# Row norms of phase 1 from the variance on GpSimd, and the split of the expert weights at another place in the order

## The chip, the cores and the metric

The kernel runs on one core of one Trainium2 chip. The metric is the device time of one execution in microseconds. The engines are called PE (TensorE), DVE (VectorE), ACT (ScalarE), POOL (GpSimd) and SP (SyncE, which here only issues DMAs).

## The reference, cut to what matters

Eight sequences of 1024 tokens with 128 features pass through a frequency-domain attention layer, a layer norm, a mixture of experts, and a second layer norm. The change lies in what leads from the first layer norm to the routing, and in how the expert weights are brought in.

```python
def _layernorm(x, axis=-1, eps=1e-05):
    m = jnp.mean(x, axis=axis, keepdims=True)
    v = jnp.var(x, axis=axis, keepdims=True)
    return (x - m) / jnp.sqrt(v + eps)
...
xs = x.reshape(T, D)
d2 = jnp.sum(xs * xs, axis=-1, keepdims=True) + jnp.sum(centroid * centroid, axis=-1)[None, :] - 2.0 * (xs @ centroid.T)
dist = jnp.sqrt(jnp.maximum(d2, 1e-12))
w, sel = jax.lax.top_k(dist, K)
...
x = _layernorm(x + _L0_attn_ref(x, ...), axis=-1)
x = _layernorm(x + _L0_ffn_ref(x, ...), axis=-1)
```

The term `sum(xs * xs)` is the squared norm of a row that has just been normalized. For such a row it equals 128 times the variance times the square of the reciprocal standard deviation.

## The kernel before

Phase 1 treats one sequence per block, in a software pipeline of ten steps, t = 0 to 9. Each engine has its own hand-written order within a step, and the steps overlap three blocks: part X of step t starts block t (Fourier matmuls, projections, scores, softmax, causal convolution, and the loading of expert t's weights), part Y carries block t - 1 (attention output, pointwise products, inverse transform, residual, statistics of the layer norm), and part T carries block t - 2 (normalized rows, their transposes, the products with the centroids). Steps 0, 1 and 2 are written out, steps 3 to 7 are a hardware loop, and steps 8 and 9 have no part X. Phase 2 then routes and runs the experts.

The parts that the change touches, in the order in which each engine has them in a step:

- ACT copies PSUM results out in turn: PT (L506), XF (L512), OT (L518), QB (L530), kT (L534), VB (L539). Then it writes the eight tiles of normalized rows `x1s` (L548), `Vs` (L555), the first `x1T` (L498), two exponentials (L562), two GELUs (L571), eight squares of `x1s` with their row sums (L575, which fill `sq`), the two rounded copies of expert t's weights (L580 and L581, semaphore `whi_done`), and at the end `gtan`, `gate` and `xln`.
- POOL subtracts the last row from the loaded weights (L744, `wsub_done`), normalizes the softmax (L749, twice), then runs three Newton iterations for the reciprocal standard deviation (L754 to L760) with `ya` and `nmr` (L762, L764), and then the weights' low parts, the loaded weight minus its rounded copy (L769 for 684 columns, L772 for 384, `wlo_done`).
- DVE builds XL (L646), convolves the real half (L627 and six L630), scales VT (L658), starts the convolution of the imaginary half (L627 and one L630), takes the maximum and difference of the first half of the scores (L668, L672), runs two more convolution taps (L630), does the second half of the scores (L668, L672), runs the last three taps (L630), combines AL (L680), and goes on with sums, residual and statistics.
- PE runs without choice of its own: among others DFT (L357), PT products (L365), projections (L375 to L391), pointwise products (L402, after kT), scores (L409, L411), VT and x1s transposes (L420, L337), output projection (L432), then, after AL, L441, L443 and the inverse transform (L452, L453), the centroid products (L459) and the transposes of Pb (L347).
- SP issues, per step, `xt` (L290), six weight loads into `st` and `stl` (L298 to L304) after `whi_done` and `wlo_done` of the step before, then, after `x1s`, the store of the rows (L308) and `xres` (L313).

Of the kernel before, what the change touches and what calls it, by code (L numbers as in the profile page):

```python
# [7 lines left out]
P = 128  # L8
B, SEQ, D = 8, 1024, 128
# [8 lines left out]
TB = SEQ // P  # L18
NT = B * TB
LT = NC * LOW  # L20
E, HF, TOPK = 8, 342, 2
# [129 lines left out]
def phase1(nc, g):  # L151
# [13 lines left out]
    with ctx:  # L165
# [58 lines left out]
        c15 = sb("c15", [P, TB])  # L224
        c0 = sb("c0", [P, TB])
        nmr = sb("nmr", [P, TB])
        xsq = sb("xsq", [P, TB, D])
        st = sb("st", [P, 2 * HF + 3 * D])
        stl = sb("stl", [P, 2 * HF])
        st2 = st[0:HG + 1, 2 * HF:2 * HF + 3 * D].rearrange("p (k d) -> p k d", k=3)  # L230
# [234 lines left out]
        def _(act):  # L465
# [27 lines left out]
            def step(t, X, Y, T):  # L493
# [47 lines left out]
                if T:  # L541

                    act.wait_ge(s["rstd_done"], t - 1)
                    act.wait_ge(s["t_done"], 2 * (t - 2))
                    act.wait_ge(s["rows_out"], 16 * (t - 2))
                    act.wait_ge(s["sq_done"], TB * (t - 2))
                    for j in range(TB):
                        nc.scalar.activation(x1s[:, j, :], xres[:, j, :], ACT.Identity, bias=nmr[:, j:j + 1], scale=y0[:, j:j + 1]).then_inc(s["x1_done"], 1)  # L548
                if Y:

                    for h in range(2):
                        act.wait_ge(s["vt_done"], 2 * (t - 1) + h + 1)
                        if T:
                            act.wait_ge(s["z_done"], 2 * (t - 1))
                        nc.scalar.activation(Vs[:, 4 * h:4 * h + 4, :].rearrange("p j d -> p (j d)"), ps[:, 2 + h, :], ACT.Copy).then_inc(s["vs_ev"], 1)  # L555
# [9 lines left out]
                if X:  # L565

                    for i, (y, n) in enumerate(((YR, HR), (YI, HI))):
# [1 line left out]
                        if Y:  # L569
                            act.wait_ge(s["pw_done"], 2 * t)  # L570
                        nc.scalar.activation(G[:, i, :, 0:2 * n], y[:, :, :].rearrange("p (j c) f -> p j (c f)", c=2), ACT.Gelu).then_inc(s["gelu_done"], 1)  # L571
                if T:
                    act.wait_ge(s["x1_done"], TB * (t - 1))
                    for j in range(TB):
                        nc.scalar.activation(xsq[:, j, :], x1s[:, j, :], ACT.Square, accum_out=sq[:, bass.ds((t - 2) * TB + j, 1)]).then_inc(s["sq_done"], 1)  # L575
                if X:

                    act.wait_ge(s["wsub_done"], t + 1)
                    e = bass.ds(t, 1)
                    nc.scalar.activation(wts[:, e, 0:2 * HF].rearrange("p a h -> p (a h)"), st[:, 0:2 * HF], ACT.Copy).then_inc(s["whi_done"], 1)  # L580
                    nc.scalar.activation(wts[0:HG + 1, e, W2:WE].rearrange("p a (k w d) -> p (a k) w d", k=3, w=2)[:, :, 0, :], st2[:, :, :],  # L581
                                         ACT.Copy).then_inc(s["whi_done"], 1)

                    act.wait_ge(s["xln_done"], t + 1)
                    nc.scalar.activation(gtan[:, :], ps[:, 6, P:P + NC], ACT.Tanh, scale=0.5 / C).then_inc(s["tan_done"], 1)
                    act.wait_ge(s["tan_done"], t + 1)
                    if Y:
                        act.wait_ge(s["vg_done"], 2 * t)
                    nc.scalar.activation(gate[:, :], gtan[:, :], ACT.Copy, bias=0.5, scale=0.5).then_inc(s["gate_done"], 1)
                    act.wait_ge(s["xln_done"], t + 1)  # L590
                    if Y:
                        act.wait_ge(s["al_done"], t)
                    else:
                        act.wait_ge(s["prep_al"], 2)
                    nc.scalar.activation(xln[:, :], ps[:, 6, 2 * P:3 * P], ACT.Copy, scale=al[:, 0:1]).then_inc(s["xln_ev"], 1)
# [4 lines left out]
        def _(dve):  # L600
# [35 lines left out]
            def step(t, X, Y, T):  # L636
# [52 lines left out]
                if Y:  # L689

                    dve.wait_ge(s["xres_in"], 16 * t)
                    if T:
                        dve.wait_ge(s["x1_done"], TB * (t - 1))
                    for h in range(2):
                        dve.wait_ge(s["z_done"], 2 * (t - 1) + h + 1)
                        xr = xres[:, 4 * h:4 * h + 4, :].rearrange("p j d -> p (j d)")
                        v.scalar_tensor_tensor(out=xr, in0=xr, scalar=2.0, in1=ps[:, 2 + h, :], op0=ALU.mult, op1=ALU.add).then_inc(s["zs_done"], 1)
                    for j in range(TB):
                        if j % 4 == 0:
                            dve.wait_ge(s["zs_done"], 2 * (t - 1) + j // 4 + 1)  # L700
                        v.bn_stats(bn[:, j, :], xres[:, j, :]).then_inc(s["bn_done"], 1)
                    dve.wait_ge(s["bn_done"], TB * t)
                    dve.sem_inc(s["bn_seen"], 1)
                    for j in range(TB):
                        v.bn_aggr(mv[:, j, :], bn[:, j, :]).then_inc(s["mv_done"], 1)

                    dve.wait_ge(s["mv_done"], TB * t)
                    v.tensor_scalar(vh[:, :], mv[:, :, 1], EPS, None, ALU.add).then_inc(s["seed_done"], 1)
                    dve.wait_ge(s["seed_done"], 4 * (t - 1) + 1)
                    v.tensor_scalar(ya[:, :].bitcast(I32), vh[:, :].bitcast(I32), 1, None, ALU.arith_shift_right).then_inc(s["seed_done"], 1)  # L710
                    dve.wait_ge(s["seed_done"], 4 * (t - 1) + 2)
                    v.tensor_scalar(y0[:, :].bitcast(I32), ya[:, :].bitcast(I32), -1, MAGIC, ALU.mult, ALU.add).then_inc(s["seed_done"], 1)
                    v.tensor_scalar(vh[:, :], vh[:, :], 0.5, None, ALU.mult).then_inc(s["seed_done"], 1)
                if T and not Y:

                    dve.wait_ge(s["lg_ev"], B - 1)
                    dve.wait_ge(s["sq_done"], TB * (B - 1))
                    links = [0]

                    def link(ins):  # L720
                        links[0] += 1
                        ins.then_inc(s["top_two"], 1)
                        dve.wait_ge(s["top_two"], links[0])

                    top_two(nc, g, 0, (B - 1) * TB, link)
# [8 lines left out]
        def _(pool):  # L734
            v = nc.gpsimd
            v.memset(c0[:, :], 0.0)
            v.memset(c15[:, :], 1.5).then_inc(s["c15_done"], 1)
            pool.wait_ge(s["c15_done"], 1)

            def step(t, X, Y, T):  # L740
                if X:

                    pool.wait_ge(s["w_in"], 96 * (t + 1))
                    v.tensor_tensor(st[:, 0:2 * HF], st[:, 0:2 * HF], stl[:, :], ALU.subtract).then_inc(s["wsub_done"], 1)  # L744
                    for i in range(2):
                        pool.wait_ge(s["rec_done"], 2 * t + i + 1)
                        if Y:
# [2 lines left out]
                if Y:  # L750

                    pool.wait_ge(s["seed_done"], 4 * t)
                    for n in range(3):
                        v.tensor_tensor(ya[:, :], y0[:, :], y0[:, :], ALU.mult).then_inc(s["newton"], 1)  # L754
                        pool.wait_ge(s["newton"], 13 * (t - 1) + 4 * n + 1)
                        v.tensor_tensor(yb[:, :], ya[:, :], vh[:, :], ALU.mult).then_inc(s["newton"], 1)
                        pool.wait_ge(s["newton"], 13 * (t - 1) + 4 * n + 2)
                        v.tensor_tensor(yb[:, :], c15[:, :], yb[:, :], ALU.subtract).then_inc(s["newton"], 1)
                        pool.wait_ge(s["newton"], 13 * (t - 1) + 4 * n + 3)
                        ins = v.tensor_tensor(y0[:, :], y0[:, :], yb[:, :], ALU.mult).then_inc(s["newton"], 1)  # L760
                        pool.wait_ge(s["newton"], 13 * (t - 1) + 4 * n + 4)
                    v.tensor_tensor(ya[:, :], mv[:, :, 0], y0[:, :], ALU.mult).then_inc(s["newton"], 1)  # L762
                    pool.wait_ge(s["newton"], 13 * t)
                    v.tensor_tensor(nmr[:, :], c0[:, :], ya[:, :], ALU.subtract).then_inc(s["rstd_done"], 1)  # L764
                if X:

                    pool.wait_ge(s["whi_done"], 2 * (t + 1))
                    e = bass.ds(t, 1)
                    v.tensor_tensor(wts[:, e, 2 * HF:4 * HF].rearrange("p a h -> p (a h)"), st[:, 0:2 * HF],  # L769
                                    wts[:, e, 0:2 * HF].rearrange("p a h -> p (a h)").bitcast(F32), ALU.subtract).then_inc(s["wlo_done"], 1)  # L770
                    w2 = wts[0:HG + 1, e, W2:WE].rearrange("p a (k w d) -> p (a k) w d", k=3, w=2)
                    v.tensor_tensor(w2[:, :, 1, :], st2[:, :, :], w2[:, :, 0, :].bitcast(F32), ALU.subtract).then_inc(s["wlo_done"], 1)  # L772

            steps(pool, step)

# [626 lines left out]
```

## Time and profile before

| | |
|---|---|
| median of 3 runs | 670.14 us (669.39 to 672.36) |
| profiled execution, its own time | 669.25 us |
| span in its profile | 667.4 us |
| PE busy | 550.8 us (83%) |
| DVE busy | 502.3 us (75%) |
| ACT busy | 374.2 us (56%) |
| POOL busy | 310.5 us (47%) |

The span is what the profile records from the first to the last instruction; the execution's own time holds 1.85 us more around it. Phase 1 is about the first 262 us of the span, routing lies between it and 320.9 us, and the experts fill the rest. A row of the timeline gives start, duration, engine, line, operation, output and input with shapes, how many instructions were merged, and in brackets how long the engine had been idle before it and what ended that idle time.

### The profile page before, as it was taken

To read this page: it belongs to the slowest core of one execution; us is meant where nothing else is said; L and a number is where in the kernel's file an instruction comes from. 1 tells how busy PE (TensorE), PEld (TensorE's weight loads), DVE (VectorE), ACT (ScalarE), POOL (GpSimd) and SP (SyncE) were. 2 spreads that over 40 slices of the span, in tenths; PEclk is the share of its full clock that TensorE was granted. 3 is DMA by queue.
4 is the path that set the end of the run, shared out by engine and by line. 5 is a ranking of instruction groups with operands and counts; after the bars stand their busy time and mean duration, and the time that the engine had idled before them with its cause. 6 is when DMAs were issued, how large, how long until landed. Compare 5 with 4: busy or idle time off the path is not lost.

```text
span 667.4 us, 14125 instructions
## 1 busy us (share of the span) xinstructions
PE 550.8 (83%) x4005; PEld 514.2 (77%) x4005; DVE 502.3 (75%) x1303; ACT 374.2 (56%) x879; POOL 310.5 (47%) x457
## 2 busy tenths in 40 slices
PE   3778999989999753212499999999999999999971
PEld 2667888877888642012499999999999999999971
DVE  2657867777777454799167778888898988889983
ACT  3465796788886824102255555556666666656651
POOL 0031562445434422109454444447676766553644
PEclk9879997999997975555699999999999999999995
DMA  9140315135054021020000000001111111000100
GB/s 242 46 116 1 101 48 149 47 99 147 22 125 115 5 58 34 5 16 0 22 18 18 22 20 18 19 19 34 33 35 34 39 34 36 27 26 9 34 24 33
DMA packets 50012, 32.23 MB, mean 48 GB/s; under 512 B 14128, under 2 KB 47488, under 8 KB 49952
## 3 DMA queue, kind: packets, MB, share of 16 engines
q1 hardware_dynamic: 45008, 21.92, 13.1%
q0 software_dynamic: 4224, 8.75, 4.7%
q10 hardware_dynamic: 720, 0.82, 0.4%
q8 instruction: 31, 0.51, 0.3%
q14 instruction: 29, 0.24, 0.1%
HBM read 22.78 MB, written 8.69 MB: 47 GB/s over the span
## 4 chain that ended last, share of the span: by engine, by line
PE 45%; DVE 3%; issue 2%; POOL 1%; ACT 0%; DMA 0%; DVEq 0%; POOLq 0%; SPq 0%
PE ps L1174 21%; PE ps L1192 11%; PE ps L1182 7%; PE ps L1193 4%; DVE xs L1363 1%; PE ps L1206 1%; DVE h L1346 0%; DMA xs<-rows_dram,idx 0%; ACT hh L1267 0%; POOL out_dram L1147 0%; DVE y L1321 0%; DVE bn L1295 0%; POOL xs L1143 0%; DVEq L1363 0%; DVE yb L1319 0%
## 5 line engine op out<-in xcount | busy, mean ns | idle before, releaser
L1174 PE MATMUL ps<-wts,xh 128*128 x624 | 167.8, 333 | 0.4 <-issue 0.4
L1192 PE MATMUL ps<-wts,hh 114*128 (+1 forms) x468 | 119.6, 341 | 4.0 <-DVE xs L1363 3.4
L1363 DVE SCALAR_TENSOR_TENSOR xs<-ps,xs 128x128 f32 x312 | 108.3, 347 | 17.5 <-DVE xs L1363 11.6
L1156 POOL TENSOR_TENSOR xl<-xT,xh 127x128 fp32r<-127x128 f32 x156 | 68.5, 459 | 106.7 <-ACT xh L1248 106.6
L1174 PEld LDWEIGHTS ps<-wts,xh 128*128 128x128 f32 x624 | 113.3, 193 | 0.8 <-issue 0.7
L1193 PE MATMUL ps<-wts,hl 114*128 (+1 forms) x468 | 104.9, 224 | 0.0
L1174 PE MATMUL ps<-wts,xl 128*128 x312 | 100.7, 323 | 0.0
L1259 ACT ACTIVATE sg<-ps 128x684 f32<-128x684 f32 x78 | 57.9, 743 | 74.9 <-PE ps L1174 74.9
L1267 ACT ACTIVATE hh<-ps 114x768 fp32r<-114x768 f32 x78 | 63.4, 812 | 57.0 <-PE ps L1182 57.0
L1192 PEld LDWEIGHTS ps<-wts,hh 114*128 114x128 f32 (+1 forms) x468 | 89.1, 190 | 8.0 <-issue 8.0
L1193 PEld LDWEIGHTS ps<-wts,hl 114*128 114x128 f32 (+1 forms) x468 | 90.6, 194 | 0.0
L1353 DVE TENSOR_TENSOR hl<-ps,hh 114x768 fp32r<-114x768 f32 x78 | 74.6, 956 | 14.5 <-ACT hh L1267 10.6
L1346 DVE TENSOR_TENSOR h<-ps,sg 128x684 f32<-128x684 f32 x78 | 67.7, 868 | 15.2 <-PE ps L1174 14.7
L1147 POOL DMA_INDIRECT out_dram<-xs,idx x64 | 63.1, 985 | 28.8 <-issue 17.3
L1143 POOL DMA_INDIRECT xs<-rows_dram,idx x64 | 61.9, 966 | 12.5 <-issue 5.3
L1182 PE MATMUL ps<-cr,h 128*114 128x128 f32 x468 | 63.8, 273 | 0.4 <-DVE hl L1353 0.4
L1174 PEld LDWEIGHTS ps<-wts,xl 128*128 128x128 f32 x312 | 60.0, 192 | 0.0
L1182 PEld LDWEIGHTS ps<-cr,h 128*114 128x114 f32 x468 | 54.8, 134 | 2.4 <-DVE hl L1353 0.7
L744 POOL TENSOR_TENSOR st<-st,stl 128x684 f32<-128x684 f32 x8 | 14.0, 1750 | 64.6 <-DMA stl<-in_L_ffn_W_dram 64.6
L1248 ACT ACTIVATE xh<-xT 127x128 fp32r x156 | 39.1, 301 | 2.3 <-PE ps L1174 0.9
L411 PEld LDWEIGHTS ps<-kT,QB 128*128 128x128 f32 x256 | 31.8, 202 | 3.6 <-issue 3.6
L630 DVE SCALAR_TENSOR_TENSOR YI<-XF,dw,YI 128x432 f32<-128x432 f32 (+5 forms) x48 | 33.7, 702 | 1.1
(226 smaller groups left out, 1061.3 us busy)
## 6 DMA issues: line engine op xcount, KB each, us to landing
xt<-_attn_hidden_states_dram SPq DMA_DIRECT2D x8, 512.0 KB, 7.1
xres<-_attn_hidden_states_dram SPq DMA_DIRECT2D x8, 512.0 KB, 6.7
rows_dram<-x1s SPq DMA_DIRECT2D x8, 512.0 KB, 5.4
st<-in_L_ffn_W_dram SPq DMA_DIRECT2D x16, 171.0 KB
st<-in_L_ffn_Wg_dram SPq DMA_DIRECT2D x8, 171.0 KB
stl<-in_L_ffn_Wg_dram SPq DMA_DIRECT2D x8, 171.0 KB
stl<-in_L_ffn_W_dram SPq DMA_DIRECT2D x8, 171.0 KB
xs<-rows_dram,idx POOLq DMA_INDIRECT x64, 2.6
```

The lines of the kernel that those rows point to most:

```text
L1143: v.indirect_dma_start(xs[:, k, 0:RD], None, rows, bass.IndirectOffsetOnAxis(idx[:, k:k + 1], 0)).then_inc(gat[k % GATS], 16)
L1147: v.indirect_dma_start(out_rows, bass.IndirectOffsetOnAxis(idx[:, k:k + 1], 0), xs[:, k, 0:D], None).then_inc(s["scattered"], 16)
L1156: v.tensor_tensor(xl[0:D - 1, i % 2, u, :], xT[0:D - 1, bass.ds(off[u], P)], xh[0:D - 1, i % 2, u, :].bitcast(F32), ALU.subtract).then_inc ...
L1174: mm = pe.matmul(ps[:, 2 * w + u, 0:HF], a[:, t % 2, u, :], wflat[:, bass.ds(w1[u] + (b + w * HF), HF)], start=(k == 0), stop=(k == 2))
L1182: mm = pe.transpose(ps[0:HG, 4 + u, k * P:(k + 1) * P], h[:, t % 2, u, k * HG:(k + 1) * HG], ident)
L1192: pe.matmul(ps[:, 6 + u, 0:2 * D], hh[0:n, t % 2, u, k, :], w2flat[0:n, bass.ds(at, 2 * D)], start=(k == 0), stop=False)
L1193: mm = pe.matmul(ps[:, 6 + u, 0:D], hl[0:n, t % 2, u, k, :], w2flat[0:n, bass.ds(at, D)], start=False, stop=(k == 2))
L1259: nc.scalar.activation(sg[:, :, :], ps[:, 0:2, 0:HF], ACT.Silu).then_inc(s["sg_done"], 1)
L1267: nc.scalar.activation(hh[0:HG, b % 2, :, :, :].rearrange("p u k m -> p u (k m)"), ps[0:HG, 4:6, 0:3 * P], ACT.Copy).then_inc(s["hh_done"], 1)
L1346: v.tensor_tensor(h[:, t % 2, :, :], ps[:, 2:4, 0:HF], sg[:, :, :], ALU.mult).then_inc(s["h_done"], 1)
L1353: v.tensor_tensor(hl[0:HG, b % 2, :, :, :].rearrange("p u k m -> p u (k m)"), ps[0:HG, 4:6, 0:3 * P], hh[0:HG, b % 2, :, :, :].rearrange(" ...
L1363: v.scalar_tensor_tensor(out=row, in0=ps[:, 6 + u, k * D:(k + 1) * D], scalar=xsflat[:, bass.ds(off[2 + u], 1)], in1=row, op0=ALU.mult, op ...
```

## The change

Three edits, all in phase 1. The eight squares with their accumulated sums leave ACT, and POOL computes `sq` for the whole block in three instructions on [128, 8] tiles: `ya = y0 * y0`, `yb = variance * 128`, `sq = ya * yb`, behind `nmr`. The two rounded copies of the weights move on ACT from behind the squares to just behind the eight `x1s` and ahead of `Vs`. The two low parts move on POOL from behind the Newton iterations to just behind the subtraction of the last row, ahead of the softmax normalization. DVE waits for `sq` of the earlier block before it overwrites the statistics.

```diff
 # ACT
-                    act.wait_ge(s["sq_done"], TB * (t - 2))
                     for j in range(TB):
                         nc.scalar.activation(x1s[:, j, :], xres[:, j, :], ACT.Identity, ...).then_inc(s["x1_done"], 1)
+                if X:
+                    act.wait_ge(s["wsub_done"], t + 1)
+                    e = bass.ds(t, 1)
+                    nc.scalar.activation(wts[:, e, 0:2 * HF]..., st[:, 0:2 * HF], ACT.Copy).then_inc(s["whi_done"], 1)
+                    nc.scalar.activation(wts[0:HG + 1, e, W2:WE]...[:, :, 0, :], st2[:, :, :], ACT.Copy).then_inc(s["whi_done"], 1)
                 if Y:
                     for h in range(2):
...
-                if T:
-                    act.wait_ge(s["x1_done"], TB * (t - 1))
-                    for j in range(TB):
-                        nc.scalar.activation(xsq[:, j, :], x1s[:, j, :], ACT.Square, accum_out=sq[:, ...]).then_inc(s["sq_done"], 1)
-                if X:
-                    act.wait_ge(s["wsub_done"], t + 1)
-                    nc.scalar.activation(wts[:, e, 0:2 * HF]...)
-                    nc.scalar.activation(wts[0:HG + 1, e, W2:WE]...)
 # DVE
                     dve.wait_ge(s["bn_done"], TB * t)
+                    if T:
+                        dve.wait_ge(s["sq_done"], t - 1)
 # POOL
                     v.tensor_tensor(st[:, 0:2 * HF], st[:, 0:2 * HF], stl[:, :], ALU.subtract).then_inc(s["wsub_done"], 1)
+                    pool.wait_ge(s["whi_done"], 2 * (t + 1))
+                    v.tensor_tensor(wts[:, e, 2 * HF:4 * HF]..., st[:, 0:2 * HF], wts[:, e, 0:2 * HF]..., ALU.subtract).then_inc(s["wlo_done"], 1)
+                    v.tensor_tensor(w2[:, :, 1, :], st2[:, :, :], w2[:, :, 0, :]..., ALU.subtract).then_inc(s["wlo_done"], 1)
                     for i in range(2):
                         pool.wait_ge(s["rec_done"], 2 * t + i + 1)
...
                     v.tensor_tensor(nmr[:, :], c0[:, :], ya[:, :], ALU.subtract).then_inc(s["rstd_done"], 1)
-                if X:
-                    pool.wait_ge(s["whi_done"], 2 * (t + 1))
-                    v.tensor_tensor(wts[:, e, 2 * HF:4 * HF]...)
-                    v.tensor_tensor(w2[:, :, 1, :], ...)
+                    pool.wait_ge(s["rstd_done"], t)
+                    v.tensor_tensor(ya[:, :], y0[:, :], y0[:, :], ALU.mult).then_inc(s["newton"], 1)
+                    v.tensor_tensor(yb[:, :], mv[:, :, 1], c128[:, :], ALU.mult).then_inc(s["newton"], 1)
+                    pool.wait_ge(s["newton"], 15 * t)
+                    v.tensor_tensor(sq[:, bass.ds((t - 1) * TB, TB)], ya[:, :], yb[:, :], ALU.mult).then_inc(s["sq_done"], 1)
```

## Rows read from the trace of the kernel before

**Rows 1.** Busy time by stage: stretch, length, busy us of PE, PEld, DVE, ACT, POOL, clock, DMA.
```profile
172.00:197.50 25.50, 24.26 (x187) 21.41 (x186) 19.05 (x54) 21.41 (x53) 11.74 (x20) 1.00 0.40 96
103.00:110.00 7.00, 7.00 (x36) 7.00 (x36) 5.99 (x8) 3.22 (x5) 1.64 (x1) 0.51 0.97 260
...
132.00:139.00 7.00, 5.00 (x45) 4.57 (x45) 6.57 (x11) 6.09 (x9) 1.88 (x2) 1.00 1.09 277
229.00:236.00 7.00, 4.65 (x25) 4.21 (x26) 0.51 (x2) 4.74 (x11) 2.64 (x3) 0.77 0.35 92
```

**Rows 2.** Timeline of PE: steps 4, 6 and 8, where it waits.
```profile
137.91 0.40 PE L441 MATMUL ps<-XL,pwT 128*128 128x16 f32 x2 [2.00 <-DVE AL L680]
...
178.14 1.99 PE L402 MATMUL ps<-G,pwT 128*128 128x256 f32 x8 [0.58 <-ACT kT L534]
...
188.83 0.39 PE L441 MATMUL ps<-XL,pwT 128*128 128x16 f32 x2 [0.67 <-DVE AL L680]
...
232.53 0.92 PE L337 MATMUL ps<-cr,x1s 128*128 128x128 f32 x4 [2.30 <-ACT x1s L548]
```

**Rows 3.** Timeline of DVE: step 3's AL, then from scores to AL in step 6.
```profile
110.72 0.35 DVE L680 SCALAR_TENSOR_TENSOR AL<-ps,al,xln 128x128 f32<-128x128 f32 x1 [0.94 <-PE ps L432]
...
182.41 0.69 DVE L668 TENSOR_REDUCE mx<-ps 128x8 f32<-128x512 f32 x1 [0.48 <-PE ps L411]
...
183.74 1.31 DVE L630 SCALAR_TENSOR_TENSOR YI<-XF,dw,YI 128x416 f32<-128x416 f32 x2
...
186.30 1.86 DVE L630 SCALAR_TENSOR_TENSOR YI<-XF,dw,YI 128x384 f32<-128x384 f32 x3
188.42 0.35 DVE L680 SCALAR_TENSOR_TENSOR AL<-ps,al,xln 128x128 f32<-128x128 f32 x1 [0.26 <-DVE YI L630]
```

**Rows 4.** Timeline of ACT, step 6: x1s, first square, the two rounded copies.
```profile
179.12 3.19 ACT L548 ACTIVATE x1s<-xres,nmr,y 128x128 f32<-128x128 f32 x8
185.10 1.08 ACT L555 ACTIVATE Vs<-ps 128x512 f32<-128x512 f32 x2 [2.79 <-PE ps L420]
...
191.89 0.29 ACT L575 ACTIVATE xsq<-x1s 128x128 f32<-128x128 f32 x1
...
194.23 0.76 ACT L580 ACTIVATE wts<-st 128x684 f32 x1
194.89 0.51 ACT L581 ACTIVATE wts<-st 115x384 f32 x1
```

**Rows 5.** Timeline of POOL, step 6: end of Newton, low parts, the subtraction.
```profile
177.97 0.20 POOL L764 TENSOR_TENSOR nmr<-c,ya 128x8 f32<-128x8 f32 x1
178.18 1.63 POOL L769 TENSOR_TENSOR wts<-st,wts 128x684 f32 x1
179.77 1.00 POOL L772 TENSOR_TENSOR wts<-st,wts 115x384 f32 x1
188.18 1.64 POOL L744 TENSOR_TENSOR st<-st,stl 128x684 f32<-128x684 f32 x1 [7.41 <-DMA stl<-in_L_ffn_W_dram]
```

**Rows 6.** Timeline of DVE and POOL together, step 4 and routing.
```profile
134.05 3.19 DVE L630 SCALAR_TENSOR_TENSOR YI<-XF,dw,YI 128x384 f32<-128x384 f32 x3
...
134.59 1.64 POOL L744 TENSOR_TENSOR st<-st,stl 128x684 f32<-128x684 f32 x1 [6.21 <-DMA stl<-in_L_ffn_W_dram]
...
265.75 1.61 POOL L1021 TENSOR_TENSOR blo<-braw,bhi 8x684 fp32r<-8x684 f32 x1
265.79 1.66 DVE L806 TENSOR_TENSOR eq<-eq,cr 128x64 f32<-128x64 f32 x1
```

**Rows 7.** Timeline of ACT and DVE, steps 0 and 1.
```profile
25.86 1.20 ACT L539 ACTIVATE VB<-ps 64x512 f32<-64x512 f32 x2
...
29.70 1.31 DVE L630 SCALAR_TENSOR_TENSOR YI<-XF,dw,YI 128x416 f32<-128x416 f32 x2
...
47.54 1.19 ACT L539 ACTIVATE VB<-ps 64x512 f32<-64x512 f32 x2
...
50.34 0.44 DVE L627 TENSOR_SCALAR YI<-XF,dw 128x448 f32<-128x448 f32 x1
```

More of the change, by code:

```diff
@@ L226, in phase1 @@
         nmr = sb("nmr", [P, TB])
-        xsq = sb("xsq", [P, TB, D])
+        c128 = sb("c128", [P, TB])
         st = sb("st", [P, 2 * HF + 3 * D])
@@ L545, in step @@
                     act.wait_ge(s["rows_out"], 16 * (t - 2))
-                    act.wait_ge(s["sq_done"], TB * (t - 2))
                     for j in range(TB):
                         nc.scalar.activation(x1s[:, j, :], xres[:, j, :], ACT.Identity, bias=nmr[:, j:j + 1], scale=y0[:, j:j + 1]).then_inc(s["x1_done"], 1)
+                if X:
+                    act.wait_ge(s["wsub_done"], t + 1)
+                    e = bass.ds(t, 1)
+                    nc.scalar.activation(wts[:, e, 0:2 * HF].rearrange("p a h -> p (a h)"), st[:, 0:2 * HF], ACT.Copy).then_inc(s["whi_done"], 1)
+                    nc.scalar.activation(wts[0:HG + 1, e, W2:WE].rearrange("p a (k w d) -> p (a k) w d", k=3, w=2)[:, :, 0, :], st2[:, :, :],
+                                         ACT.Copy).then_inc(s["whi_done"], 1)
                 if Y:
@@ L571, in step @@
                         nc.scalar.activation(G[:, i, :, 0:2 * n], y[:, :, :].rearrange("p (j c) f -> p j (c f)", c=2), ACT.Gelu).then_inc(s["gelu_done"], 1)
-                if T:
-                    act.wait_ge(s["x1_done"], TB * (t - 1))
-                    for j in range(TB):
-                        nc.scalar.activation(xsq[:, j, :], x1s[:, j, :], ACT.Square, accum_out=sq[:, bass.ds((t - 2) * TB + j, 1)]).then_inc(s["sq_done"], 1)
                 if X:
-                    act.wait_ge(s["wsub_done"], t + 1)
[L579 to L582, printed above, removed]
                     act.wait_ge(s["xln_done"], t + 1)
@@ L716, in step @@
                     dve.wait_ge(s["lg_ev"], B - 1)
-                    dve.wait_ge(s["sq_done"], TB * (B - 1))
+                    dve.wait_ge(s["sq_done"], B - 1)
                     links = [0]
@@ L736, in _ @@
             v.memset(c0[:, :], 0.0)
+            v.memset(c128[:, :], float(D))
             v.memset(c15[:, :], 1.5).then_inc(s["c15_done"], 1)
@@ L744, in step @@
                     v.tensor_tensor(st[:, 0:2 * HF], st[:, 0:2 * HF], stl[:, :], ALU.subtract).then_inc(s["wsub_done"], 1)
+                    pool.wait_ge(s["whi_done"], 2 * (t + 1))
+                    e = bass.ds(t, 1)
+                    v.tensor_tensor(wts[:, e, 2 * HF:4 * HF].rearrange("p a h -> p (a h)"), st[:, 0:2 * HF],
+                                    wts[:, e, 0:2 * HF].rearrange("p a h -> p (a h)").bitcast(F32), ALU.subtract).then_inc(s["wlo_done"], 1)
+                    w2 = wts[0:HG + 1, e, W2:WE].rearrange("p a (k w d) -> p (a k) w d", k=3, w=2)
+                    v.tensor_tensor(w2[:, :, 1, :], st2[:, :, :], w2[:, :, 0, :].bitcast(F32), ALU.subtract).then_inc(s["wlo_done"], 1)
                     for i in range(2):
@@ L754, in step @@
                         v.tensor_tensor(ya[:, :], y0[:, :], y0[:, :], ALU.mult).then_inc(s["newton"], 1)
-                        pool.wait_ge(s["newton"], 13 * (t - 1) + 4 * n + 1)
+                        pool.wait_ge(s["newton"], 15 * (t - 1) + 4 * n + 1)
                         v.tensor_tensor(yb[:, :], ya[:, :], vh[:, :], ALU.mult).then_inc(s["newton"], 1)
-                        pool.wait_ge(s["newton"], 13 * (t - 1) + 4 * n + 2)
+                        pool.wait_ge(s["newton"], 15 * (t - 1) + 4 * n + 2)
@@ L758, in step @@
                         v.tensor_tensor(yb[:, :], c15[:, :], yb[:, :], ALU.subtract).then_inc(s["newton"], 1)
-                        pool.wait_ge(s["newton"], 13 * (t - 1) + 4 * n + 3)
+                        pool.wait_ge(s["newton"], 15 * (t - 1) + 4 * n + 3)
                         ins = v.tensor_tensor(y0[:, :], y0[:, :], yb[:, :], ALU.mult).then_inc(s["newton"], 1)
-                        pool.wait_ge(s["newton"], 13 * (t - 1) + 4 * n + 4)
+                        pool.wait_ge(s["newton"], 15 * (t - 1) + 4 * n + 4)
@@ L762, in step @@
                     v.tensor_tensor(ya[:, :], mv[:, :, 0], y0[:, :], ALU.mult).then_inc(s["newton"], 1)
-                    pool.wait_ge(s["newton"], 13 * t)
+                    pool.wait_ge(s["newton"], 15 * (t - 1) + 13)
                     v.tensor_tensor(nmr[:, :], c0[:, :], ya[:, :], ALU.subtract).then_inc(s["rstd_done"], 1)
-                if X:
-                    pool.wait_ge(s["whi_done"], 2 * (t + 1))
[L768 to L772, printed above, removed]
+                    pool.wait_ge(s["rstd_done"], t)
```

## The prediction, on record before the changed kernel was seen

> **What bounds the kernel now.** I read the page first, then the busy times by stage, then the timelines of one step, engine by engine. Phase 2 is untouched, so only the steps of phase 1 matter. In step 6 PE is busy 24.26 of 25.50 us at the full clock (2.4 GHz), while ACT is busy 21.41, DVE 19.05 and POOL 11.74 [rows 1]. PE has only two notable holes: 0.58 us for kT ahead of L402, and 0.67 us for AL ahead of L441 [rows 2]. The first follows from four QB copies and kT on ACT behind PE's own projections, and the edited work is not among them. The second is the end of a DVE chain without a hole: maximum, difference, two taps, second half of the scores, three taps, AL. AL starts 0.26 us behind the last tap, released by it [rows 3]. So whatever delays DVE between 182.41 and 188.16 delays PE one for one. PE bounds the step, and DVE's scores-and-taps chain stands right behind it.
>
> **What leaves ACT.** The squares run from 191.89 to 194.23, 2.34 us; the two rounded copies take from 194.23 to 195.40, 1.17 us [rows 4]. At the end of a step ACT is thus free 3.5 us earlier. No hole of PE ends with the work that ACT does next: PE's only wait on ACT in this step is kT [rows 2], whose chain starts at PE. I price this relief at 0. What covers it is PE's own stream; were the cover gone, it could give back at most both holes, 1.25 us a step. In step 8 PE waits 2.30 us for x1s, but x1s there waits for POOL's Newton chain, not for ACT's earlier work, so nothing is gained there either.
>
> **The rounded copies at their new place.** ACT ends x1s at 182.31 and is idle 2.79 us before Vs [rows 4]. The copies need 1.17, so they end at 183.48 and Vs is not moved. They now wait for POOL's subtraction. Behind them in ACT's queue stand Vs, x1T and the exponentials, and PE waits for these. The subtraction must therefore end by about 182.3.
>
> **The three small instructions on POOL.** Newton ends at 178.17 [rows 5]. A [128, 8] instruction takes 0.20 us there and the starts in such a chain are some 0.3 apart, so `sq` is ready at about 179.0. The old low parts (178.18 to 180.77) are no longer in between, so the subtraction runs from about 179.1 to 180.7, 1.6 us ahead of its need. This supposes that the weights have landed. In the old order their six loads wait for low parts that end at 180.77, and the subtraction waits 7.41 us for them until 188.18 [rows 5]; in the new order the loads go out at about 186, and their subtraction comes nearly a step later, at 204. On SP's queue the row store, xres and the next xt come ahead of the six loads, so xres is earlier if anything. Cost 0. DVE's new wait is for a value that is one step old: 0.
>
> **The low parts at their new place.** This is the term that counts. The old low parts lay under PSUM reads and holes of DVE. Now they start when the copies end, at 183.5, and last 1.63 + 1.00 = 2.63 us [rows 5]. DVE's two taps want to start at 183.74 [rows 3], and these read two SBUF tensors. What that does, the trace shows twice. In step 4 POOL's subtraction of 1.64 us started inside the three last taps, and they took 3.19 us [rows 6] against 1.86 without it [rows 3]: 1.33 us lost. In the routing a DVE instruction on 64 columns that began 0.04 us after a POOL instruction of 1.61 us took 1.66 us [rows 6]. So DVE stands still while POOL runs, and resumes 0.2 to 0.3 us before POOL's recorded end. That the loss reaches PE is seen in step 4 too: PE waits 2.00 us for AL instead of 0.67, 1.33 more [rows 2].
>
> The Trainium skill has this as a rule (SBUF — State Buffer, section "SBUF: two separate sides"): a DVE instruction with two SBUF inputs and a GpSimd instruction that reads SBUF exclude each other for the whole instruction, whichever starts first. This speaks against the new place; read strictly, without the 0.2 us of overlap, it would make the term below 2.4 instead of 2.0 in a full step. The trace agrees apart from that overlap.
>
> Step by step:
> - Steps 2, 5 and 6 (alike in the old trace): 2.63 less the 0.24 that POOL starts before the tap, less 2 x 0.2 of overlap, is 2.0 us each, 6.0 in all. Whether the tap slips between the two POOL instructions or not, the second tap is as late.
> - Step 4: the same 2.0, but the subtraction has left the three last taps, which gives back 1.33: 0.7.
> - Steps 3 and 7: in the old trace the clock is at 1.2 GHz around there (granted 0.51 from 103 to 110 [rows 1]), PE is the late one and AL waited 0.94 for it [rows 3] in spite of a subtraction inside the taps. With that gone about 2 us of slack cover the 2.0: 0.
> - Step 0: no x1s. ACT is free at 27.06, the copies end at 28.23, the low parts at 30.86; the taps wanted 29.70 [rows 7]. 1.16 less 0.4 is 0.8, and PE then waits for the softmax of this chain.
> - Step 1: ACT free at 48.73, copies to 49.90, low parts to 52.53; L627 wanted 50.34 [rows 7]. 2.19 less 0.4, less the hole of 0.48 ahead of the maximum that stands in a step [rows 3], is 1.3.
>
> Sum: 6.0 + 0.7 + 0 + 0.8 + 1.3 = 8.8 us. As bounds for a full step I keep 0.9 (POOL gets its turn only behind both taps, and the long part then lies under maximum and difference, twice about 0.7 us of DVE work that reads PSUM [rows 3]) and 2.63 less 0.24, 2.4.
>
> **The clock.** PE's wait for AL grows from 0.67 to about 2.7 us. A wait of 2.00 us in step 4 [rows 2] left the clock up, granted 1.00 from 132 to 139 [rows 1]; at 2.30 us in step 8 [rows 2], among other short work, it went to 1.2 GHz for a part of the stretch: granted 0.77 over 7 us, which costs 0.23 x 7 = 1.6 us of PE time [rows 1]. The new wait lies beyond both. I take one such fall over the phase, 1.6 us, with 0 and six (9.6) as ends. The stretches of low clock in steps 3 and 7 may also fall elsewhere or not at all; each costs some 3 us of PE time (0.49 x 7 [rows 1]) and hides 2 us of the new delay, so that moving one changes little.
>
> **Result.** 8.8 + 1.6 = 10.4 us on the profiled execution's own 669.25 us (span 667.4 and 1.85 around it) gives 679.65. The median of the runs shown is 670.14, 0.9 above; I say 680.
>
> **Rivals.**
> - *The port is shared partly.* POOL always loses at first, and each step loses 0.9: 3 x 0.9, step 4 gives back 0.4, steps 0 and 1 lose about 0.2 and 0.5, in sum 3.0, so 672 to 673. For it: POOL's place is a matter of 0.2 us, the time between the end of the copies and the tap. Against it: that order favours POOL. 0.14.
> - *The clock falls in most steps* behind the longer wait: 8.8 + 4 to 7 falls, 684 to 690. For it: step 8. Against it: step 4. 0.21.
> - *ACT's relief counts* (the other side). If ACT's late start were what holds PE, all but the moved subtraction would act through ACT, and PE's two holes would close: up to 6 x 1.25 = 7.5 us, 662 to 666. It decides once the holes ahead of L402 or L441 shrink. Against it: neither is released by edited work. 0.05.
> - *No collision*: the low parts end up where they disturb nothing, only step 4's 1.33 us are gained, 668 to 669. It needs the copies to end after 188 or the low parts before 181. 0.08.
> - *The subtraction comes late*, because the weights or POOL are late: ACT holds Vs. The margin is 1.6 us on each side; beyond it PE loses one for one on top of the 8.8, some 680 to 684. 0.07.
> - *My forecast*: full collision, none to three falls of the clock, 677 to 683. 0.45.
>
> **How the numbers follow.** About 0.5% (3.35 us, to 666.8 and 673.5) is what a measurement of this kernel can tell from no change. Faster by more: the ACT case and a chance cluster of missing clock stretches, 0.06. Within: no collision, and most of the partly shared case, 0.17. Slower: the rest, 0.77. The range reaches from 671, below the partly shared case, to 689, near the top of the clock case; about 0.13 lies below it and 0.07 above.
>
> **What would show it.** In a full step: L580 and L581 between x1s and Vs; L744 at Newton's end plus 1 us; L769 and L772 across the taps of L630, two of which take about 3.3 us instead of 1.31; L441 waiting about 2.7 us for AL, released by YI's last tap; the step about 2 us longer in 2, 5 and 6. The taps of step 4 back at 1.86. Wrong would be: taps of unchanged length, an AL wait that stays below 1 us, or a step that begins earlier because PT does.

## Result, and the profile after

| | median | runs | span of the profiled execution |
|---|---|---|---|
| before | 670.99 us | 669.39 to 672.36 (4) | 667.4 us |
| changed | 677.51 us | 677.02 to 678.54 (4) | 676.7 us |

The changed kernel is slower: ratio 1.0107, 95% interval 1.0067 to 1.0147. The profiled execution took 678.54 us against 669.25.

In the changed file the lines have moved: the taps of the convolution are L626 (L630 before), maximum and difference L664 and L668, AL L676, the copies L552 and L553, the low parts L746 and L749, the subtraction L743, `sq` L771 to L774.

DVE of the changed kernel in step 6, the stretch that answers to [rows 3]:

```profile
190.41 0.69 DVE L664 TENSOR_REDUCE mx<-ps 128x8 f32<-128x512 f32 x1 [0.48 <-PE ps L411]
...
191.74 3.23 DVE L626 SCALAR_TENSOR_TENSOR YI<-XF,dw,YI 128x416 f32<-128x416 f32 x2
...
194.89 0.68 DVE L664 TENSOR_REDUCE mx<-ps 128x8 f32<-128x512 f32 x1
...
196.21 1.86 DVE L626 SCALAR_TENSOR_TENSOR YI<-XF,dw,YI 128x384 f32<-128x384 f32 x3
...
198.34 0.35 DVE L676 SCALAR_TENSOR_TENSOR AL<-ps,al,xln 128x128 f32<-128x128 f32 x1 [0.26 <-DVE YI L626]
```

POOL in the same stretch:

```profile
185.96 0.20 POOL L769 TENSOR_TENSOR nmr<-c,ya 128x8 f32<-128x8 f32 x1
...
186.79 0.20 POOL L774 TENSOR_TENSOR sq<-ya,yb 128x8 f32 x1 [0.19 <-POOL yb L772]
187.13 1.63 POOL L743 TENSOR_TENSOR st<-st,stl 128x684 f32<-128x684 f32 x1
191.60 1.63 POOL L746 TENSOR_TENSOR wts<-st,wts 128x684 f32 x1 [2.83 <-ACT wts L553]
193.20 1.35 POOL L749 TENSOR_TENSOR wts<-st,wts 115x384 f32 x1
```

ACT in the same stretch, answering to [rows 4], and its first work of the next step:

```profile
187.12 3.19 ACT L547 ACTIVATE x1s<-xres,nmr,y 128x128 f32<-128x128 f32 x8
190.22 0.76 ACT L552 ACTIVATE wts<-st 128x684 f32 x1
190.88 0.51 ACT L553 ACTIVATE wts<-st 115x384 f32 x1
193.10 1.09 ACT L561 ACTIVATE Vs<-ps 128x512 f32<-128x512 f32 x2 [1.71 <-PE ps L420]
...
205.42 1.08 ACT L506 ACTIVATE PT<-ps 128x512 f32<-128x512 f32 x2 [4.86 <-PE ps L347]
```

PE, at the start of its L441 in steps 0 to 7 of the changed kernel. The column of brackets is what the reader compares with [rows 2]:

```profile
30.19 0.35 PE L441 MATMUL ps<-XL,pwT 128*128 128x16 f32 x2
...
59.29 0.40 PE L441 MATMUL ps<-XL,pwT 128*128 128x16 f32 x2 [2.66 <-DVE AL L676]
...
87.51 0.40 PE L441 MATMUL ps<-XL,pwT 128*128 128x16 f32 x2 [2.51 <-DVE AL L676]
...
116.58 0.40 PE L441 MATMUL ps<-XL,pwT 128*128 128x16 f32 x2 [2.60 <-DVE AL L676]
...
143.97 0.39 PE L441 MATMUL ps<-XL,pwT 128*128 128x16 f32 x2 [2.60 <-DVE AL L676]
...
171.36 0.39 PE L441 MATMUL ps<-XL,pwT 128*128 128x16 f32 x2 [2.60 <-DVE AL L676]
...
198.74 0.40 PE L441 MATMUL ps<-XL,pwT 128*128 128x16 f32 x2 [2.58 <-DVE AL L676]
...
226.13 0.40 PE L441 MATMUL ps<-XL,pwT 128*128 128x16 f32 x2 [2.60 <-DVE AL L676]
```

What to see. POOL starts the low part at 191.60, 0.14 us before DVE's first tap. The two taps take 3.23 us instead of 1.31, so 1.92 us are lost (1.94 for the first, from 191.74, and 1.25 for the second, from 193.72), and the rest of DVE's chain (0.68, 0.69, 1.86, AL) keeps its length and moves as a whole. PE then waits 2.6 us for AL. The second low part starts at 193.20, is recorded with 1.35 instead of 1.00 us, and spans the end of the first tap (193.68). ACT, relieved of the squares and with the copies done earlier, only gains idle time, 4.86 us ahead of PT, released by PE.

The time between two starts of L441 shows where the 9.3 us of span came from. The column "before" is from the trace before (its starts of L441 are 30.41, 58.35, 83.05, 111.12, 137.91, 163.37, 188.83 and 216.91), the column "after" from the rows above:

| step | before | after | difference | what is in it |
|---|---|---|---|---|
| 1 | 27.94 | 29.10 | +1.16 | wait for AL 1.50 to 2.66 (+1.16); step 0's softmax 0.7 later, made up by PE work behind it that is 0.7 shorter, at a clock that is low for less of it |
| 2 | 24.70 | 28.22 | +3.52 | wait for AL 0.65 to 2.51 (+1.86), low clock after step 1's wait (+1.66) |
| 3 | 28.07 | 29.07 | +1.00 | wait for AL +2.60, low clock after step 2's wait +1.67, the old stretch of low clock gone (-3.27) |
| 4 | 26.79 | 27.39 | +0.60 | wait for AL 2.00 to 2.60 |
| 5 | 25.46 | 27.39 | +1.93 | wait for AL 0.67 to 2.60 |
| 6 | 25.46 | 27.38 | +1.92 | the same, 2.58 |
| 7 | 28.08 | 27.39 | -0.69 | wait for AL +2.60, the old stretch of low clock gone (-3.29) |
| sum | | | +9.44 | |

The phase starts 0.22 us earlier in the profile after, and the rest of the kernel is 0.1 us longer: 9.44 - 0.22 + 0.1 = 9.3.

The clock of the changed kernel, around the waits of steps 1 and 2 and over steps 5 and 6 (columns as in [rows 1], the clock is the third number from the right):

```profile
59.50:66.50 7.00, 6.22 (x29) 4.15 (x29) 3.02 (x9) 1.41 (x5) 2.04 (x2) 0.76 0.00 0
87.00:94.00 7.00, 6.49 (x32) 4.78 (x32) 2.91 (x7) 2.36 (x6) 2.04 (x2) 0.76 0.28 67
144.00:171.40 27.40, 24.22 (x185) 21.38 (x185) 20.86 (x55) 19.16 (x37) 12.62 (x22) 1.00 0.34 89
171.40:198.80 27.40, 24.24 (x185) 21.39 (x185) 20.85 (x55) 19.15 (x37) 12.62 (x22) 1.00 0.35 90
```

In the first two, 24% of 7.0 us are lost to the 1.2 GHz level, 1.7 us each, behind a wait for AL. PE's own work in a full step is what it was, 24.2 us. Steps 5 and 6 stand at full clock in both kernels and are 1.93 and 1.92 us longer, so the clock alone is not what made the kernel slower.

### The profile page after: what moved, and what is told of

The parts are those of the page before. It is cut to its first block, busy times and chain, and to the rows that moved or that the text cites. A ratio compares the mean times of both kernels' runs of the same rounds, so it can differ in the third digit from the quotient of the medians.

```text
span 676.7 us, 13979 instructions
## 1 busy us (share of the span) xinstructions
PE 546.6 (81%) x4005; PEld 508.9 (75%) x4005; DVE 510.4 (75%) x1303; ACT 356.2 (53%) x751; POOL 317.6 (47%) x482
## 4 chain that ended last, share of the span: by engine, by line
PE 44%; DVE 3%; issue 2%; POOL 1%; ACT 0%; DMA 0%; DVEq 0%; POOLq 0%; SPq 0%
PE ps L1176 21%; PE ps L1194 11%; PE ps L1184 7%; PE ps L1195 4%; DVE xs L1365 1%; PE ps L1208 1%; DVE h L1348 0%; ACT hh L1269 0%; DMA xs<-rows_dram,idx 0%; POOL out_dram L1149 0%; DVE y L1323 0%; DVE bn L1297 0%; POOL xs L1145 0%; DVEq L1365 0%; DVE yb L1321 0%
## 5 line engine op out<-in xcount | busy, mean ns | idle before, releaser
L626 DVE SCALAR_TENSOR_TENSOR YI<-XF,dw,YI 128x432 f32<-128x432 f32 (+5 forms) x48 | 42.7, 890 | 1.1
L754 POOL TENSOR_TENSOR Pb<-Sb,rs 128x512 f32<-128x512 f32 x16 | 16.3, 1042 | 42.6 <-DVE rs L684 42.6
L759 POOL TENSOR_TENSOR ya<-y 128x8 f32<-128x8 f32 x24 | 7.5, 312 | 57.4 <-DVE vh L711 56.2
```

## Experiments

**Theory.** The loss is the collision of the low parts on POOL with DVE's two taps, carried to PE by AL. **Rivals.** The copies ahead of Vs on ACT cost the time; the squares' move costs or gives something; the clock alone does it (steps 5 and 6 above speak against that).

**One part alone: the squares.**

```diff
 # the changed kernel; ACT: the two copies back behind the GELUs
 # POOL: the two low parts back, now behind sq
-                    pool.wait_ge(s["whi_done"], 2 * (t + 1))
-                    v.tensor_tensor(wts[:, e, 2 * HF:4 * HF]...)   # behind the subtraction
...
                     v.tensor_tensor(sq[:, bass.ds((t - 1) * TB, TB)], ya[:, :], yb[:, :], ALU.mult)
+                if X:
+                    pool.wait_ge(s["whi_done"], 2 * (t + 1))
+                    v.tensor_tensor(wts[:, e, 2 * HF:4 * HF]...)
```

> The squares go to GpSimd, the copies and low parts of the weights stay where the kernel before has them. Theory (low parts against DVE's convolution taps): ScalarE's relief gives 0, PE still waits 0.58 us for kT and about 0.7 for AL; but the low parts start some 0.9 us later behind the three small instructions and run into L627 of the imaginary half, which then takes about 1.1 instead of 0.45 us; less the hole of 0.48 behind it, 0.2 to 0.4 us a step, so 0 to 3 us over the kernel before. Rival (ScalarE's late start held PE): 3 to 7 us faster. Rival (the squares on GpSimd are themselves the loss): all of the 6.5 us stand here.

Measured: 663.35 us (662.45 to 663.53, 4 runs) against 670.66 (666.62 to 673.9, 9 runs), ratio 0.9884 (0.9847 to 0.9921). The gain is clear of the noise, and the range of the theory (0 to 3 us slower) missed it; the time fits the rival (3 to 7 us faster). The trace shows that the rival's mechanism, shorter waits of PE in each step, isn't what happened. Steps 3, 4, 6 and 7 of this kernel:

```profile
84.50:110.00 25.50, 24.25 (x185) 21.40 (x185) 19.41 (x55) 18.94 (x37) 12.51 (x23) 1.00 0.39 102
110.00:135.70 25.70, 24.15 (x184) 21.30 (x185) 19.70 (x55) 19.38 (x38) 12.16 (x23) 1.00 0.32 88
161.30:186.80 25.50, 24.19 (x185) 21.34 (x185) 19.54 (x55) 19.10 (x37) 11.40 (x22) 1.00 0.36 86
186.80:212.30 25.50, 24.18 (x184) 21.34 (x184) 19.47 (x55) 19.11 (x37) 12.22 (x22) 1.00 0.40 104
```

and steps 3 and 7, the two slow ones, of the kernel before:

```profile
83.10:111.20 28.10, 27.52 (x185) 24.67 (x185) 20.41 (x55) 21.27 (x53) 12.28 (x20) 0.88 0.45 119
188.90:217.00 28.10, 27.52 (x185) 24.67 (x185) 20.42 (x55) 21.36 (x53) 13.03 (x20) 0.88 0.40 105
```

None of the steps 3 to 7 became shorter than the 25.46 us of steps 5 and 6 before: here they take 25.5 to 25.8. What is gone are the two stretches at 1.2 GHz (2.6 and 2.5 us), and most of what the subtraction cost in step 4 (1.0 us net). Between the starts of L441 in steps 0 and 7 that makes up the 6.0 us by which this kernel is shorter (180.46 against 186.50); a phase that starts 1.45 us later and a rest that is 1.41 us shorter cancel, so that the spans differ by 6.0 us too (661.4 and 667.4). So ACT's relief gives nothing to a step at equal clock, as the theory says. The theory had no term for the clock, and the clock made most of the gain. All four runs of this kernel lie below all nine of the kernel before, so the gain isn't one lucky execution; why the stretches are gone is not shown. The expected graze was there too, in step 4:

```profile
127.35 0.70 DVE L622 TENSOR_SCALAR YI<-XF,dw 128x448 f32<-128x448 f32 x1
128.09 1.29 DVE L625 SCALAR_TENSOR_TENSOR YI<-XF,dw,YI 128x432 f32<-128x432 f32 x1
```

0.45 and 0.67 us became 0.70 and 1.29 while the low parts ran (126.17 to 128.91), and PE waited 0.97 instead of 0.67 us for AL.

**The other part alone: the weights.** The changed kernel with the eight squares and sums back on ACT and the three instructions off POOL.

```diff
 # ACT, behind the GELUs
+                if T:
+                    act.wait_ge(s["x1_done"], TB * (t - 1))
+                    for j in range(TB):
+                        nc.scalar.activation(xsq[:, j, :], x1s[:, j, :], ACT.Square, accum_out=sq[:, ...])
 # POOL
...
-                    v.tensor_tensor(sq[:, bass.ds((t - 1) * TB, TB)], ya[:, :], yb[:, :], ALU.mult)
```

> The squares stay on ScalarE, copies and low parts go to their new places. Theory: the loss is all here, 677 to 679 us, two taps take 3.2 us instead of 1.31, PE waits 2.6 us for AL; the squares hide in ScalarE's wait before PT. Rival (the squares' move is the loss): 670 to 672.

Measured: 679.00 us (675.67 to 680.27), ratio 1.0104 (1.0059 to 1.0149), the same as the whole change. In steps 2 to 7 the two taps took 3.17 to 3.27 us, and PE waited 2.52 to 2.65 us for AL in all seven steps. The loss is in the weights' part, whether or not ACT carries the squares. This kernel and the changed one have also lost the two old stretches of low clock in steps 3 and 7, as squares_only has. So the gain of squares_only doesn't add to the loss here: the whole change already contains it.

**Only the low parts moved.**

```diff
 # the changed kernel, POOL
                     v.tensor_tensor(st[:, 0:2 * HF], st[:, 0:2 * HF], stl[:, :], ALU.subtract)
-                    (wait for whi_done, two low parts)
                     for i in range(2):
                         pool.wait_ge(s["rec_done"], 2 * t + i + 1)
                         v.tensor_tensor(Pb[:, i, :, :], ...)
+                    (wait for whi_done, two low parts)
```

> The changed kernel with one thing moved: GpSimd does the low parts behind the softmax normalization (Pb), ahead of Newton, in a stretch in which DVE reads PSUM or one SBUF tensor. The copies stay at their new place on ScalarE. Theory: the taps are back at 1.31 and 1.86 us, PE waits 0.67 us for AL in every step, the 1.33 us of step 4 are gained too: 667 to 671. Rival (the copies ahead of Vs, or another wait on ScalarE, are the loss): stays at 677.

Measured: 665.62 us (661.26 to 666.56), ratio 0.9899 (0.9849 to 0.9950), 1.4 us below the expected range. DVE in step 7, then DVE and POOL at the end of step 6:

```profile
208.95 1.31 DVE L626 SCALAR_TENSOR_TENSOR YI<-XF,dw,YI 128x416 f32<-128x416 f32 x2
...
211.51 1.87 DVE L626 SCALAR_TENSOR_TENSOR YI<-XF,dw,YI 128x384 f32<-128x384 f32 x3
213.63 0.35 DVE L676 SCALAR_TENSOR_TENSOR AL<-ps,al,xln 128x128 f32<-128x128 f32 x1 [0.26 <-DVE YI L626]
```

```profile
191.40 0.69 DVE L693 SCALAR_TENSOR_TENSOR xres<-xres,ps 128x512 f32<-128x512 f32 x1 [1.07 <-PE ps L453]
193.07 0.69 DVE L693 SCALAR_TENSOR_TENSOR xres<-xres,ps 128x512 f32<-128x512 f32 x1 [0.98 <-PE ps L453]
193.68 1.64 DVE L697 BATCH_NORM_STATS2 bn<-xres 128x6 f32<-128x128 f32 x8
...
191.42 1.64 POOL L751 TENSOR_TENSOR wts<-st,wts 128x684 f32 x1
193.03 1.00 POOL L754 TENSOR_TENSOR wts<-st,wts 115x384 f32 x1
196.91 0.20 POOL L759 TENSOR_TENSOR ya<-y 128x8 f32<-128x8 f32 x1 [2.89 <-DVE vh L711]
```

The taps are back at 1.31, the wait at 0.65 to 0.67 us in steps 2 to 7 (none in step 5, at low clock), with the copies still ahead of Vs. The same POOL work, 2.64 us, now lies beside DVE's residual and statistics and costs nothing; 2.9 us of POOL's idle time are still left ahead of Newton. One stretch of low clock was left in the profiled execution, now in step 5 (28.08 us instead of 25.47). This settles that the low parts and not the copies are the cause: 11.9 us lie between this kernel and the changed one by their medians (677.51 and 665.62, each beside its own runs of before, 670.99 and 670.66). From the start of L441 in step 0 to that in step 7 the two traces take 195.94 and 182.36 us, 13.6 apart.

**The copies back as well.**

```diff
 # low_behind_pb, ACT: copies from behind x1s back to behind the GELUs
-                if X:
-                    (wait for wsub_done, two copies)
                 if Y:
                     for h in range(2):
...
                         nc.scalar.activation(G[:, i, :, 0:2 * n], ...)
+                if X:
+                    (wait for wsub_done, two copies)
```

> As low_behind_pb, and the two copies are back behind the GELUs on ScalarE, where the squares' place is now empty. Theory: same as low_behind_pb within 1 us, 667 to 671, if the low parts still end before Newton starts; they start about 1.3 us later, with some 2.7 us left. Rival (the copies' place matters by itself): 2 us or more away from low_behind_pb.

Measured: 665.63 us (660.77 to 667.34, 6 runs), ratio 0.9902 (0.9857 to 0.9948), again below the expected range. Equal to low_behind_pb: the place of the copies on ACT doesn't matter as long as the low parts lie well.

**Closing the hole ahead of AL.** AL doesn't use what the last tap computes; it stands behind it only by DVE's own order. So one tap can go behind AL.

```diff
 # DVE
-                    conv(t, 1, not Y, range(4, KS))
+                    conv(t, 1, not Y, range(4, KS - 1))
                 if Y:
                     ... AL ...
+                if X:
+                    conv(t, 1, not Y, range(KS - 1, KS))
```

On the kernel before:

> The kernel before with AL combined on DVE ahead of the last convolution tap instead of behind it. If the chain of DVE up to AL is what makes PE wait ahead of L441, the wait of 0.67 us goes to about 0.1 and that of 2.00 us in step 4 to about 1.4: 0.6 us for each step not at low clock, 3 to 4 us faster, 666 to 668. If AL waits for PE's own output projection anyway, nothing changes. Stretches of low clock, about 2.6 us each, can move either way.

Measured: 661.26 us (657.35 to 663.24) against 669.57 (667.95 to 672.99, 17 runs), ratio 0.9869 (0.9837 to 0.9901). That is 8.3 us, where 3 to 4 were expected. In steps 2, 5 and 6 there is no wait for AL; in steps 3, 4 and 7, where the subtraction still collides with the taps, it is 0.96, 1.16 and 0.96 us. The rest is the clock again, in the profiled execution at least: it has no stretch of low clock behind the start of L441 in step 1 and up to that of step 7.

On the changed kernel:

> The changed kernel with the same edit. The low parts still hit the two taps ahead (3.2 us instead of 1.31), one tap of 0.6 us leaves the chain: the wait for AL goes from 2.60 to about 2.0 us, about 0.6 us a step for seven steps, 672 to 674. If the collision were not in the chain to AL, the wait would fall to near 0 here.

Measured: 672.15 us (670.34 to 677.37, 12 runs), ratio 1.0055 (1.0027 to 1.0084). The wait fell from 2.60 to 1.56 to 1.74 us, by about 1.0 instead of the 0.6 expected: besides the tap's 0.6 us the idle time behind it (0.26 us in front of AL) has left the chain too. The same edit makes the kernel before faster by 1.3%, while this kernel with it is still 0.55% slower than the kernel before. It has three stretches of low clock; two of them, again behind a wait for AL:

```profile
136.00:143.00 7.00, 5.38 (x27) 3.91 (x26) 4.65 (x11) 5.29 (x10) 2.04 (x2) 0.76 0.80 210
190.00:197.00 7.00, 5.36 (x30) 3.98 (x29) 5.13 (x11) 5.80 (x10) 2.04 (x2) 0.80 0.88 237
```

On low_behind_pb:

> low_behind_pb with the same edit. No collision with taps and no hole ahead of L441: a step takes about 24.9 us, PE waits for kT alone; 4 us below low_behind_pb without stretches of low clock, 658 to 663.

Measured: 657.80 us (656.97 to 662.20), ratio 0.9822 (0.9803 to 0.9841). This is the fastest version, 1.8% below the kernel before. PE's waits of steps 0 to 9, longest first:

```profile
PE ps L337 <- ACT x1s L547: 15.1, 2, 12.0
PE ps L347 <- POOL Pb L750: 5.2, 1, 5.2
PE ps L402 <- ACT kT L534: 4.1, 7, 0.6
```

The wait for AL, 18.2 us in seven steps in the changed kernel, is down to 0.6 us in step 1 alone; what is left in the other steps is kT. Steps without low clock take 24.8 us between starts of L441.

On squares_only:

> squares_only with the same edit. The low parts still run into L627 of the imaginary half (0.1 to 0.3 us a step). Steps of about 24.9 to 25.1 us. If squares_only owed its 663 to steps without a stretch of low clock and not to shorter steps, this one need not be faster than late_al_early: 659 to 664, more if one or two stretches of low clock (2.6 us each) come back.

Measured: 662.12 us (661.70 to 662.91), ratio 0.9894 (0.9871 to 0.9916), within what was expected. It gained only 1.2 us on squares_only by the medians. It is also no faster than before_al_early, which has the squares on ACT (661.26): by these times moving the squares gains nothing once AL stands ahead of the last tap. Against late_al_early it is 4.3 us slower by the medians, and the profiled executions don't show why, as they took the same time (662.24 and 662.20). From L441 of step 0 to that of step 7 this one takes 175.90 us, without a stretch of low clock, but with 25.51 and 25.34 us in steps 4 and 7, about 1.2 more in the two than 24.80 each. The other takes 179.65 us, with two such stretches. Behind step 7 this one is 3.65 us longer (452.89 against 449.24). What the place of the low parts behind Newton costs by the medians stays open.

## Why the prediction was right, and where it was not

- *What bounds the kernel, and ACT's relief at 0.* Right at equal clock. ACT's 3.5 us turned into idle time ahead of PT, and squares_only has none of the steps 3 to 7 shorter than a step at full clock before. In step 8 PE had waited 1.05 us for PT, which the prediction didn't list; that wait fell to 0.34, and the wait for x1s behind it grew from 2.30 to 3.04, so nothing was gained there. But squares_only as a whole is 7.3 us faster, most of it by missing stretches of low clock, and the prediction's 0 has no such term.
- *Copies, small instructions, weights' loads at 0.* Right. The subtraction ended at 188.76, 1.5 us ahead of the copies (1.6 was predicted), and Vs was released by PE as before.
- *The collision at 2.0 us a step.* Right: 1.92 in the taps, 1.93 and 1.92 in steps 5 and 6, 1.86 in step 2, 0.60 in step 4 (0.7 predicted), 1.16 for step 1's own (1.3), 0.69 for step 0 (0.8; PE's wait for Pb grew from 5.24 to 5.93). The experiments show it as the cause: low_behind_pb takes it away and the loss is gone, weights_only has it without the squares' move and shows the whole loss. The Trainium skill's rule that the two exclude each other for the whole instruction (SBUF — State Buffer, section "SBUF: two separate sides") is borne out in kind by 3.23 against 1.31 us here; the strict reading gave 2.4 us for a step, and 1.92 was measured.
- *Steps 3 and 7 at 0, hidden behind low clock.* The step that failed. The prediction took the low clock of these steps as a cover for the new delay. The old stretches are absent in the changed kernel, so the steps showed the collision in full (waits of 2.60 us for AL) and no longer had the 3.3 us each of PE time that the low level had cost. The prediction had said that moving one changes little, and in sum that held: with both gone, step 7 is 0.69 us shorter and step 3, less a fall behind step 2's wait, 0.67. So the price of 0 was off by little, but not for the reason given.
- *The clock at one fall of 1.6 us.* The size of a fall was right (1.66 and 1.67), the number was two in the profiled execution, after the waits of steps 1 and 2, and not in the five others with the same wait.
- *The sum.* Over steps 0 to 7 the collision cost 12.0 us and not 8.8. The clock gave back 2.6 us in sum and did not cost 1.6: two falls (3.3) were added, while the two old stretches (5.2, with the 0.67 us of AL's wait that each had covered taken off) and 0.7 in step 1 went. 12.0 + 3.3 - 5.2 - 0.7 = 9.4. The two misses offset each other, so that 10.4 lies so near to the 9.3 us of the spans is in part luck.
- *The time.* Forecast 679.65 for the profiled execution, measured 678.54; forecast 680 for the median, measured 677.51. The difference of the medians is 6.5 us, that of the profiled executions 9.3: the kernel before moves between 666.6 and 673.9 over all its runs, so one execution is not a firm base. By the medians the effect is two thirds of the 10 us that was forecast.

## What to carry to other kernels

Work that is moved to an idle engine or an idle place still needs the right neighbours: here a long GpSimd instruction with two SBUF inputs cost nothing beside DVE's PSUM reads and statistics, and 1.9 us of 2.6 beside DVE instructions with two SBUF inputs that lead to the path. Removing work from an engine that nobody waits for made no step shorter at equal clock; look first for the holes of the bounding engine and move what stands directly ahead of them. And before a gain of 1% is credited to an edit, compare step lengths at equal clock, since in the profiled execution of squares_only the clock made 5.1 of 6.0 us.

## What the runs showed of the hardware beyond that

- PE's clock fell to 1.2 GHz behind waits as short as 1.6 us (three times in after_al_early: 0.76 granted over 7 us from 136), but not behind each of them: five waits of 2.6 us in the changed kernel left it up. The waits are not shown to be the cause: late_al_early has a fall of the same size (granted 0.76 over 7 us from 124.5) in step 4, which takes 26.45 us instead of 24.80 and has no wait for AL.
- Stretches of about 7 us at 1.2 GHz also occur while PE is fully busy ([rows 1], from 103 to 110). Each makes its step 2.5 to 2.6 us longer where AL's wait of 0.67 us is hidden by it, and 3.3 us in late_al_early, where there is no such wait. They sat in steps 3 and 7 before, in step 5 of low_behind_pb, in step 7 of both_late, in step 6 of late_al_early, and in none of the steps 2 to 7 of the changed kernel, weights_only and squares_only, though these kernels have the same PE program. What places them stays open; no run here separates it.
- DVE and POOL took turns by instruction in the collision: the first low part (191.60 to 193.23), then DVE's first tap (to 193.68), then the second low part (recorded 193.20 to 194.55, 0.35 us longer than alone), then the second tap (to 194.97). A tap of some 0.65 us took 1.94 and 1.25 us.
